# A 30-step recurrent loop: plain fp32 products in place of split fp32r ones, two-tile statistics, and a sum shared by two engines

### What does this kernel compute?

```python
x = x + gnn(_layernorm(x), adj, W, a)             # the first stage, about a sixth of the time

def step(h, _):                                   # the second stage, 30 times
    h = h + 0.01 * jnp.tanh(h)
    h = h * jax.nn.sigmoid(h)
    h = _layernorm(h, ln_w, ln_b)                 # (h - mean) * rsqrt(var + 1e-5) * ln_w + ln_b
    h = jnp.einsum('bsc,dc->bsd', h, W) + b
    return (h, None)
x = x + scan(step, _layernorm(x), length=30)
```

### What was edited?

The split is gone: ScalarE copies the transposed state once, into plain fp32 (`g_t`), and each block is one fp32 product with `w_c`. The transposes are written as plain transposes. One statistics call now covers two tiles, read interleaved, so that its even half is one tile and its odd half the other; the aggregation is gone, and GpSimd takes the third number of each half, the sum of squared deviations, adds 256 x eps and takes the power -0.5. The missing factor 16 lies in the weights. GpSimd adds tanh to the first three tiles of a unit and VectorE to the fourth; Silu waits for both.

```diff
+OWN = (UT - 1) * C
+ROOT = 16.0
     GpSimd, per unit:
-                    pool.wait_ge(f_mv, n + 1)
-                    nc.gpsimd.tensor_tensor(ve[:, u], mv[:, u, :, 1], eps_t[:, 0:UT], ALU.add).then_inc(f_ve, 1)
+                    pool.wait_ge(f_bn, n + 1)
+                    nc.gpsimd.tensor_tensor(ve[:, u], st[:, u, :, 2], eps_sum[:, 0:UT], ALU.add).then_inc(f_ve, 1)
...
-                    nc.gpsimd.tensor_tensor(state[:, u], state[:, u], th[:, j % TR], ALU.add).then_inc(f_u, 1)
+                    nc.gpsimd.tensor_tensor(state[:, u, 0:OWN], state[:, u, 0:OWN], th[:, j % TR, 0:OWN],
+                                            ALU.add).then_inc(f_u, 1)
     TensorE, per unit (the transposes of unit j-2 come first):
-                if live(4):
-                    multiply(m0, j - 4, range(UT // 2))
-                if live(2):
...
-                    for c in range(CB):
-                        last = nc.tensor.matmul(ps[:, q + c, own:UT * P], neg_ident[:],
-                                                g_hi[:, r, c, own:UT * P], start=False, stop=True,
-                                                skip_group_check=True)
-                    last.then_inc(f_sub, 1)
-                if live(4):
-                    multiply(m0, j - 4, range(UT // 2, UT)).then_inc(f_mm, 1)
+                    pe.wait_ge(f_gt, m0 + m + 1)
+                    if not (isinstance(m0, int) and m0 + m < 2):
+                        pe.wait_ge(f_z, m0 + UNITS + m - 1)
+                    for t in range(UT):
+                        for c in range(CB):
+                            last = nc.tensor.matmul(ps[:, q + t // 2, t % 2 * C:(t % 2 + 1) * C],
+                                                    g_t[:, r, c, t * P:(t + 1) * P], w_c[:, c], start=(c == 0),
+                                                    stop=(c == CB - 1))
+                    last.then_inc(f_mm, 1)
     ScalarE, per unit (copy of j-3, Silu of j-2, Tanh of j):
-                    nc.scalar.activation(g_hi[:, r], ps[:, q:q + 2], ACT.Copy).then_inc(f_hi, 1)
+                    nc.scalar.activation(g_t[:, r], ps[:, q:q + 2], ACT.Copy).then_inc(f_gt, 1)
...
                     act.wait_ge(f_u, m0 + m + 1)
+                    act.wait_ge(f_ud, m0 + m + 1)
...
-                    nc.scalar.activation(g_lo[:, r, :, own:UT * P], ps[:, q:q + 2, own:UT * P],
-                                         ACT.Copy).then_inc(f_lc, 1)
     VectorE:
-                for t in range(UT):
-                    last = V.bn_stats(st[:, u, t], state[:, u, t * C:(t + 1) * C])
+                for t in range(0, UT, 2):
+                    last = V.bn_stats(st[:, u, t:t + 2].rearrange("p a b -> p (a b)"),
+                                      state[:, u, t * C:(t + 2) * C].rearrange("p (t c) -> p c t", t=2))
                 last.then_inc(f_bn, 1)
...
+            def last_tile_sum(m0, m):
+                u = m % UNITS
+                dve.wait_ge(f_t, m0 + m + 1)
+                V.tensor_tensor(state[:, u, OWN:UF], state[:, u, OWN:UF], th[:, m % TR, OWN:UF],
+                                ALU.add).then_inc(f_ud, 1)
...
                         if not (isinstance(k, int) and k * UNITS + u + 3 >= SLOTS):
                             stats(k * UNITS, u + 3)
-                        if not (isinstance(k, int) and k * UNITS + u + 2 >= SLOTS):
-                            rest(k * UNITS, u + 2)
-                        if not (isinstance(k, int) and k * UNITS + u + 3 >= SLOTS):
-                            aggregate(k * UNITS, u + 3)
+                        if not (isinstance(k, int) and k * UNITS + u + 4 >= SLOTS):
+                            last_tile_sum(k * UNITS, u + 4)
```

More of the change, by code:

```diff
@@ L36 @@
 SLOTS = BATCHES * STEPS * UNITS
-SETUP_STEPS = 4 + 5 + 4 * CB + 4
-def vector_tiles(m):
-    return 1 + m % 2
+SETUP_STEPS = 3 + 3 + 4 * CB + 4
 def freed(eng, sem, count):
@@ L80, in build @@
         ident = sb("ident", [P, P])
-        neg_ident = sb("neg_ident", [P, P], F32R)
         avg = sb("avg", [P, P])
@@ L84, in build @@
         eps_t = sb("eps_t", [P, 8])
+        eps_sum = sb("eps_sum", [P, 8])
         gain_t = sb("gain_t", [P, 8])
@@ L97, in build @@
         w_c = sb("w_c", [P, CB, C])
-        w_hi = sb("w_hi", [P, CB, C], F32R)
-        w_lo = sb("w_lo", [P, CB, C], F32R)
         lnw = sb("lnw", [P, CB])
@@ L133, in build @@
         x1_sb = sb("x1_sb", [P, 2, UNITS, UF])
-        st = sb("st", [P, UNITS, UT, 6])
-        mv = sb("mv", [P, UNITS, UT, 2])
+        st = sb("st", [P, UNITS, UT, 3])
         ve = sb("ve", [P, UNITS, UT])
@@ L150, in build @@
         GR = 4
-        g_hi = sb("g_hi", [P, GR, CB, UT * P], F32R)
-        g_lo = sb("g_lo", [P, GR, CB, UT * P], F32R)
+        g_t = sb("g_t", [P, GR, CB, UT * P])
         ps = ctx.enter_context(nc.psum_tensor("ps", [P, 8, 512], F32))
@@ L211, in build @@
         f_bn = sem("f_bn")
-        f_mv = sem("f_meanvar")
         f_ve = sem("f_ve")
         f_rs = sem("f_rstd")
-        f_lo = sem("g_lo_ready")
         f_z = sem("state_ready")
@@ L218, in build @@
         f_u = sem("sum_done")
+        f_ud = sem("last_tile_sum_done")
         f_g = sem("silu_done")
         f_tp = sem("g_transposed")
-        f_hi = sem("g_hi_ready")
-        f_sub = sem("g_hi_subtracted")
-        f_lc = sem("g_lo_copied")
+        f_gt = sem("g_t_copied")
         f_mm = sem("product_done")
@@ L309, in _ @@
             nc.gpsimd.memset(avg[:], 1.0 / C).then_inc(s_id, 1)
-            pool.wait_ge(s_id, 11)
+            nc.gpsimd.memset(eps_sum[:], EPS * C).then_inc(s_id, 1)
+            pool.wait_ge(s_id, 12)
             def slot(k, j, live):
@@ L382, in _ @@
         def _(pe):
-            pe.wait_ge(s_id, 11)
+            pe.wait_ge(s_id, 12)
             pe.wait_ge(s_in, 7 * 16)
@@ L389, in _ @@
             last.then_inc(s_wt, 1)
-            pe.wait_ge(s_set, 4)
+            pe.wait_ge(s_set, 3)
             for k in range(CB):
@@ L471, in _ @@
             scan_slots(pe, HALVES, HBODY, (-6, -5, -3, -1, 2, 3), slot, peeled=2)
[L473 to L488, removed]
             def slot(k, j, live):
@@ L496, in slot @@
                     pe.wait_ge(f_g, m0 + m + 1)
-                    freed(pe, f_lo, m0 + m - 1)
-                    freed(pe, f_lc, m0 + m - 1)
+                    freed(pe, f_gt, m0 + m - 1)
                     for c in range(CB):
                         for t in range(UT):
-                            last = nc.tensor.matmul(ps[:, q + c, t * P:(t + 1) * P],
-                                                    state[:, m % UNITS, t * C + c * P:t * C + (c + 1) * P],
-                                                    ident[:], start=(t == 0), stop=True, is_transpose=True,
-                                                    skip_group_check=True)
+                            last = nc.tensor.transpose(ps[:, q + c, t * P:(t + 1) * P],
+                                                       state[:, m % UNITS, t * C + c * P:t * C + (c + 1) * P],
+                                                       ident[:])
@@ L506, in slot @@
                     last.then_inc(f_tp, 1)
                 if live(4):
-                    multiply(m0, j - 4, range(UT // 2))
-                if live(2):
-                    m = j - 2
-                    q, r, own = (m % 2) * 2, m % GR, vector_tiles(m) * P
-                    pe.wait_ge(f_hi, m0 + m + 1)
-                    for c in range(CB):
-                        last = nc.tensor.matmul(ps[:, q + c, own:UT * P], neg_ident[:],
-                                                g_hi[:, r, c, own:UT * P], start=False, stop=True,
-                                                skip_group_check=True)
-                    last.then_inc(f_sub, 1)
@@ L519, in slot @@
-                if live(4):
-                    multiply(m0, j - 4, range(UT // 2, UT)).then_inc(f_mm, 1)
+                    m = j - 4
+                    q, r = 4 + (m % 2) * 2, m % GR
+                    pe.wait_ge(f_gt, m0 + m + 1)
[6 more added lines that the diff above has]
+                                                    stop=(c == CB - 1))
@@ L605, in slot @@
                     freed(act, f_u, m0 + m - TR + 1)
+                    freed(act, f_ud, m0 + m - TR + 1)
                     nc.scalar.activation(th[:, m % TR], state[:, m % UNITS], ACT.Tanh,
@@ L626, in _ @@
             for k in range(CB):
-                last = V.tensor_scalar(w_s[:, k], w_t[:, k], lnw[:, k:k + 1], GAIN, ALU.mult, ALU.mult)
+                last = V.tensor_scalar(w_s[:, k], w_t[:, k], lnw[:, k:k + 1], GAIN * ROOT, ALU.mult, ALU.mult)
             step(last)
-            dve.wait_ge(s_id, 11)
-            step(V.tensor_scalar(neg_ident[:], ident[:], -1.0, None, ALU.mult))
+            dve.wait_ge(s_id, 12)
             for k in range(CB):
@@ L636, in _ @@
                 last = V.tensor_tensor(w_c[:, k], w_s[:, k], ps[:, 1, 0:C], ALU.subtract)
[L637 to L641, removed]
+            step(last)
```

(14 more changed lines are left out.)

### What did one profiled run look like?

The page is one execution under the profiler, slowest core; times in us unless marked ns, Lnnn a source line. Parts: engine busy times, 40 slices in busy tenths (PEclk is TensorE's granted clock), DMA queues, the critical chain, the costliest instruction groups (busy, mean ns, idle before and its releaser), DMA issues.

```text
span 4777.8 us, 115787 instructions
## 1 busy us (share of the span) xinstructions
PE 4574.0 (96%) x37260; PEld 4485.9 (94%) x37260; DVE 4440.7 (93%) x15224; ACT 3932.2 (82%) x5378; POOL 3975.2 (83%) x3663
## 2 busy tenths in 40 slices
PE   7889997999999989999999989999999899999998
PEld 6778886999999989999999989999999799999998
DVE  8999998999999999999999999999999999999999
ACT  5777776888888868888888868888888688888886
POOL 4767666988898878988898868998989688899886
PEclk9998997999999999999999999999999899999999
DMA  2222223000000001000000010000000000000000
GB/s 59 69 70 68 67 67 104 0 0 0 0 0 0 0 26 44 0 0 0 0 0 0 4 66 0 0 0 0 0 0 0 35 0 0 0 0 0 0 0 35
DMA packets 87706, 85.54 MB, mean 18 GB/s; under 512 B 4720, under 2 KB 87536, under 8 KB 87664
## 3 DMA queue, kind: packets, MB, share of 16 engines
q1 hardware_dynamic: 87664, 85.08, 5.7%
HBM read 51.51 MB, written 33.55 MB: 18 GB/s over the span
## 4 chain that ended last, share of the span: by engine, by line
PE 83%; DVE 11%; issue 5%; DVEq 0%; ACT 0%; POOL 0%; DMA 0%; SPq 0%; ACTq 0%; POOLq 0%
PE ps L485 56%; PE ps L502 18%; PE ps L515 6%; DVE x_sb L671 3%; DVE nmx L696 1%; PE ps L432 1%; DVE x_sb L840 1%; DVE x_st L732 1%; PE ps L467 1%; DVE g_st L741 1%; DVE mxl L691 1%; DVE state L811 1%; DVE hn L716 0%; DVE state L777 0%; DVE x_sb L693 0%
## 5 line engine op out<-in xcount | busy, mean ns | idle before, releaser
L376 POOL TENSOR_TENSOR state<-state,th 128x1024 f32<-128x1024 f32 x960 | 2320.6, 2417 | 9.6 <-ACT th L606 9.6
L485 PE MATMUL ps<-w_hi,g_hi 128*128 128x256 f32 x7680 | 2236.3, 291 | 1.4 <-DVE g_lo L786 1.4
L485 PE MATMUL ps<-w_lo,g_hi 128*128 128x256 f32 x7680 | 2154.9, 281 | 0.0
L485 PE MATMUL ps<-w_hi,g_lo 128*128 128x256 f32 x7680 | 2154.0, 280 | 0.0
L811 DVE SCALAR_TENSOR_TENSOR state<-ps,rstd,c_bc 128x256 f32<-128x256 f32 x3840 | 1591.2, 476 | 282.7 <-PE ps L485 282.7
L589 ACT ACTIVATE g_hi<-ps 128x1024 fp32r<-128x1024 f32 x960 | 987.3, 1028 | 583.0 <-PE ps L502 582.9
L485 PEld LDWEIGHTS ps<-w_lo,g_hi 128*128 128x128 f32 x7680 | 1456.4, 190 | 0.0
L485 PEld LDWEIGHTS ps<-w_hi,g_hi 128*128 128x128 f32 x7680 | 1453.1, 189 | 1.8 <-DVE g_lo L786 1.8
L485 PEld LDWEIGHTS ps<-w_hi,g_lo 128*128 128x128 f32 x7680 | 1449.1, 189 | 0.0
L794 DVE BATCH_NORM_STATS2 st<-state 128x6 f32<-128x256 f32 x3840 | 1339.3, 411 | 0.0
L502 PE MATMUL ps<-ident,state 128*128 128x128 f32 x7680 | 1007.2, 275 | 105.0 <-issue 65.6
(11 more groups left out here) (81 smaller groups left out, 3335.4 us busy)
## 6 DMA issues: line engine op xcount, KB each, us to landing
xin<-in_x SPq DMA_DIRECT2D x64, 256.0 KB, 2.8
xres<-in_x SPq DMA_DIRECT2D x64, 256.0 KB, 2.7
x_scratch<-xres SPq DMA_DIRECT2D x64, 256.0 KB, 2.2
x_sb<-x_scratch SPq DMA_DIRECT2D x32, 512.0 KB, 8.8
out<-x_sb SPq DMA_DIRECT2D x32, 512.0 KB, 2.9
gw<-in_L_gnn_W SPq DMA_DIRECT2D x1, 256.0 KB, 2.8
a_bc<-in_L_gnn_a SPq DMA_DIRECT2D x1, 256.0 KB, 4.4
adj_i<-in_adj SPq DMA_DIRECT2D x1, 256.0 KB, 4.6
```

The source lines that it names most:

```text
L376: nc.gpsimd.tensor_tensor(state[:, u], state[:, u], th[:, j % TR], ALU.add).then_inc(f_u, 1)
L485: last = nc.tensor.matmul(ps[:, q + t // 2, t % 2 * C:(t % 2 + 1) * C], g[:, r, c, t * P:(t + 1) * P], w[:, c], start=(n == 0), stop=(n == ...
```

### What were the times without the change?

| | before |
|---|---|
| median of 3 runs | 4780.85 us |
| span of the profiled execution | 4777.8 us |
| TensorE busy | 4574.0 us (96%) |
| VectorE busy | 4440.7 us (93%) |
| ScalarE busy | 3932.2 us (82%) |
| GpSimd busy | 3975.2 us (83%) |
| sum of state and tanh on GpSimd, 128x1024 | 960 times, mean 2417 ns |
| the power that gives 1/std, on GpSimd | 960 times, mean 1019 ns |
| Silu on ScalarE, 128x1024 | 960 times, mean 1050 ns |
| Tanh on ScalarE, 128x1024 | 960 times, mean 1058 ns |
| copy from PSUM to `g_hi` on ScalarE | 960 times, mean 1028 ns |

### What happened to the run time?

Slower: a run takes 9.2% more time than it did.

The changed kernel takes 5221.51 us (median of 4 runs, 5217.45 to 5223.63) against 4780.29 us before on the same chip: 441 us more, a ratio of 1.0922 with a 95% interval of 1.0906 to 1.0937. The direction was forecast; the time lies 6.5 us above the range.

What follows compares the result with a forecast made beforehand. TensorE was taken to bound the second stage, with a VectorE chain close behind. From 4781 us: plus 327, plus some 45 for the chain, less 25, is 5128 us; range 5060 to 5215 us.

Steps and rivals of the forecast that it cites:

- TensorE bounds the loop, and plain fp32 makes its work longer: Second stage: TensorE sets the pace; eight plain fp32 products and the transposes need 4.32 us a unit instead of 3.98.
- the price of a plain product, 0.43 us at 256 columns: Loop's plain fp32 products on TensorE: about 0.43 us each, from 0.445 us at 264 columns in the first stage.
- The added time of a unit on TensorE, 0.34 us or 327 us in all: Second stage, TensorE: 0.34 us more a unit, 327 us over 960 units.
- The base of 3.98 us: Second stage before the change: one unit on TensorE, transposes to transposes, takes 3.98 us.
- 20 to 30 had been put: Three changes of batch and the end: a lighter VectorE gives back perhaps 20 to 30 us.
- The chain through VectorE: Loop, after a product: next state, statistics, fourth tile's sum, Silu; 4.4 to 4.6 us, alternating with TensorE's 4.32 us slot.
- The 45 us: Total time: some 45 us added for the chain through VectorE; a unit may take 4.35 to 4.45 us.
- Other engines' savings lie off the path: GpSimd and ScalarE: a GpSimd sum of 1.8 instead of 2.42 us and no second ScalarE copy lie off the path.
- The plain products in the loop under 0.39 us: Rival, loop on TensorE: under 3.98 us a unit, about 4740 us; faster by over 0.2% had chance 0.04.

### Why the prediction had the direction and missed the size

The main cause of the 441 us is twofold. The plain fp32 products cost 271 us: put alone into the kernel before, they made it 5055.9 us against 4785.0 us. The shared sum costs some 190 us: with it given back to GpSimd the changed kernel took 5033.5 us instead of 5221.5 us, 188 us by the times and 191 us by the ratios to the kernel before (1.0523 and 1.0922). The two-tile statistics give 22 us back, measured with the whole sum on GpSimd; what they are worth where the sum is shared, and they lie in the chain, no run shows.

- **TensorE bounds the loop, and plain fp32 makes its work longer: right.** The prediction took the price of a plain product, 0.43 us at 256 columns, from four products of the first stage, and a unit as 4.32 us. The changed kernel does eight in 3.45 us, 0.431 us each, and the three kernels in which nothing else limits (the plain products alone, the whole sum back on GpSimd, VectorE's sum one unit earlier) run at 4.32 to 4.33 us a unit. One plain product replaces three fp32r products of 0.1175 us each, 0.35 us together; it is 3.7 times one of them. The Trainium skill, page "FP8 and Floating Point Precision", section "TensorE Precision Notes", says that true FP32 takes four passes through the array. If an fp32r product is one pass, the product would be 4 x 0.1175 = 0.47 us by that rule, an estimate; the trace shows 0.43 us, and the trace decides.

- **The added time of a unit on TensorE, 0.34 us or 327 us in all: nearly right.** The base of 3.98 us was one unit read off the timeline; units alternate, and the mean is 4.01 us (3391 TensorE instructions, 34 a unit, in 400 us). The difference is 0.32 us, 307 us in all. The products alone added 271 us, so 36 us came back outside the steady loop, where 20 to 30 had been put. In the changed kernel it was 29 us: the changes of batch gave back some 40, and the loop's first transposes started 11 us later.

- **The chain through VectorE: the mechanism right, its term mis-sized, and this is the miss.** The prediction said that the next state, the statistics, the fourth tile's sum and Silu come one after the other behind a product, 4.4 to 4.6 us, that they alternate with a TensorE slot of 4.32 us, and that this adds some 45 us. The 45 us is the term that failed: it measured about 163 us. From the end of one unit's products, where the next transposes start, to the transposes that wait for the chain are 4.61 us, and the two slots take 8.99 us together, so a unit takes 4.50 and not 4.33 us. The chain's parts were forecast well (next state 1.57 us against 1.58, statistics 1.21 against 1.2, the sum 0.41 against 0.35, Silu 1.06 against 1.05), and with 0.36 us of hand-overs it came to the upper end of the forecast. The 45 us did not follow from it: a chain of 4.4 to 4.6 us that alternates with 4.32 us adds 0.04 to 0.14 us a unit, 38 to 134 us, and 45 us stands for a chain of 4.41 us. The slot that follows the wait was also 4.38 us and not 4.33, which adds some 25 us more.

- **That it is this chain, and not the sharing as such, is shown.** With VectorE's sum done one unit earlier, all work kept, the kernel took 5030.65 us, 1.0524 of the kernel before, against 1.0523 with the whole sum on GpSimd. Silu then hardly waits for VectorE's sum any more, 49.7 us in all instead of 1209.2.

- **The chain's price depends on what stands around it.** With the old split products kept, the shared sum and the two-tile statistics made the kernel 5592.6 us against 4785.0, 808 us more. There the chain is 5.44 us, as VectorE's share of the low part and a longer sum lie in it, and TensorE's slot is 4.34 us instead of 4.01. So 190 us is the price beside plain products and not a price of the sharing anywhere.

- **Other engines' savings lie off the path: right.** VectorE fell from 4440.7 to 3928.1 us of busy time and ScalarE from 3932.2 to 3465.8 us, and none of it shortened the steady loop; the two-tile statistics' 22 us came outside it. VectorE took part in the loss although its load fell, as its order, not its load, sets the chain.

- **The plain products in the loop under 0.39 us, which would have left the time at about 4740 us: did not occur.** They took 0.431 us there as in the first stage.

With the measured terms: 307 us for TensorE's slot, plus 163 us for the chain, less 29 us that came back outside the steady loop, is 441 us, the time that was measured.

### What carries over to other kernels?

When a piece of work moves to an engine with idle time, ask what stands ahead of it in that engine's order and who waits behind it. A chain that leaves the bounding engine and comes back two slots later makes two units as long as the chain and a slot together (4.61 + 4.38 = 8.99 us here, and 5.44 + 4.34 = 9.78 us with the split products), so it costs about half of what it is longer than a slot, for every unit. Here doing the piece one unit earlier removed it with no work saved, and that was worth some 190 us. Price a change of number format by the engine's turn (start to start) of the same form elsewhere in the trace, over several units, as single units alternate.

### What the hardware did that had not been expected

In these kernels VectorE's add with both inputs in SBUF did not run beside GpSimd's add: it waited inside its own recorded duration until GpSimd's instruction was over. The 128x256 sum took 0.41 us where GpSimd's sum had ended, and 1.96, 1.97 and 1.89 us in three that began 0.1 to 0.2 us behind the start of GpSimd's 1.8 us sum; with the sum moved ahead of the statistics the median of all 960 was 1.957 us, and in the changed kernel 0.409 us. In all three, and in two sums of the kernel with split products (0.64 and 1.04 us), it ended 0.27 to 0.29 us after GpSimd's. Where the sum was merely moved ahead of the statistics this turned an expected gain of 154 us into a loss of 139 us (5360.1 us), because VectorE's and GpSimd's work closed into a ring of 4.66 us a unit. The Trainium skill, page "SBUF — State Buffer", section "Who interferes with whom", states that a VectorE instruction with two SBUF inputs contends with a GpSimd instruction that reads SBUF, that the port pair they share is an exclusive lock, and that the order of issue decides who blocks. The traces agree, and in the other direction too: GpSimd's small add ahead of the power takes 0.20 us (mean 204 ns with the whole sum on GpSimd) and 0.31 us (mean 308 ns) in the changed kernel, where it starts while VectorE's sum runs. The next state, which has one input in PSUM, kept its 1.66 us for four with GpSimd's 1.82 us sum running beside it.

No semaphore shows this wait, and the profile counts it as busy time: in the kernel with the sum moved ahead, VectorE is busy 400.00 us of 400. A longer mean for the same form is the sign to look for.
